# Two scalings of the probabilities moved behind the low part of k and a transpose copy

**Profile.** The page is one execution under the profiler, slowest core; times in us unless marked ns, Lnnn a source line. Parts: engine busy times, 40 slices in busy tenths (PEclk is TensorE's granted clock), DMA queues, the critical chain, the costliest instruction groups (busy, mean ns, idle before and its releaser), DMA issues.

```text
span 897.7 us, 18953 instructions
## 1 busy us (share of the span) xinstructions
PE 792.4 (88%) x5456; PEld 652.9 (73%) x5457; DVE 609.6 (68%) x1619; ACT 515.9 (57%) x1373; POOL 357.6 (40%) x399
## 2 busy tenths in 40 slices
PE   2647999999999999999999999996898799999994
PEld 1436667777777777766766776764897699999993
DVE  0367786787787787787787788775467366666663
ACT  1424776676576576477477567571656255555551
POOL 6751322325324424423423423424146345455544
PEclk9988999999999999999999999999799799999997
DMA  5526000401400400400401500664778788888883
GB/s 150 127 70 219 9 1 1 167 2 36 167 0 35 166 0 35 166 0 35 166 0 35 166 0 30 258 269 147 258 186 249 210 210 215 221 219 219 219 206 53
DMA packets 47012, 110.58 MB, mean 123 GB/s; under 512 B 6593, under 2 KB 34082, under 8 KB 39458
## 3 DMA queue, kind: packets, MB, share of 16 engines
q0 software_dynamic: 17248, 51.38, 21.4%
q1 hardware_dynamic: 29730, 58.79, 20.7%
HBM read 74.27 MB, written 36.05 MB: 123 GB/s over the span
## 4 chain that ended last, share of the span: by engine, by line
PE 58%; DVE 14%; issue 9%; ACT 7%; POOL 5%; DMA 4%; SPq 1%; DVEq 0%; POOLq 0%; ACTq 0%
PE bank L871 11%; PE bank L702 7%; PE sbank L682 7%; PE sbank L884 7%; PE bank L670 6%; PE bank L710 5%; ACT pr L990 5%; PE bank L661 5%; PE bank L693 4%; POOL g L453 4%; DVE pr L1430 3%; PE sbank L885 3%; DVE nmax L1416 3%; DMA xr<-routed_rows 2%; DVE kT L1249 2%
## 5 line engine op out<-in xcount | busy, mean ns | idle before, releaser
L503 POOL TENSOR_SCALAR pr<-pr,rinv 128x384 f32<-128x384 f32 x96 | 125.1, 1313 | 303.5 <-DVE rinv L1420 290.8
L990 ACT ACTIVATE pr<-sbank,nmax 128x384 f32<-128x384 f32 x288 | 165.1, 585 | 69.0 <-DVE nmax L1416 68.8
L532 POOL DMA_INDIRECT out<-yv,dst x62 | 99.1, 1598 | 119.6 <-DVE yv L1600 90.6
L1416 DVE TENSOR_REDUCE nmax<-sbank 128x2 f32<-128x768 f32 x144 | 133.3, 953 | 17.4 <-PE sbank L682 12.4
L693 PE MATMUL bank<-ident,pr 128*128 128x128 f32 x864 | 112.7, 276 | 18.7 <-DVE kT L1249 17.8
L1103 ACT ACTIVATE hg<-bank,bi_t 128x256 f32<-128x256 f32 x186 | 77.6, 475 | 87.4 <-PE bank L871 87.3
L693 PEld LDWEIGHTS bank<-ident,pr 128*128 128x128 f32 x864 | 96.2, 140 | 31.9 <-DVE kT L1249 28.6
L871 PE MATMUL bank<-xT,wu 128*128 128x256 f32 x930 | 116.5, 284 | 1.5 <-DMA wu<-up_parts 0.8
L871 PEld LDWEIGHTS bank<-xT,wu 128*128 128x128 f32 x930 | 111.0, 191 | 5.8 <-issue 3.6
L670 PE MATMUL bank<-xb,wq 128*128 128x384 f32 x480 | 111.3, 363 | 1.8 <-DVE xb L1233 1.5
L884 PE MATMUL sbank<-wd,hT 128*128 x372 | 111.5, 368 | 1.0 <-DVE yv L1597 0.8
(11 more groups left out here) (208 smaller groups left out, 1123.5 us busy)
## 6 DMA issues: line engine op xcount, KB each, us to landing
wu<-up_parts POOLq DMA_DIRECT2D x32, 1152.0 KB, 6.8
up_parts<-up SPq DMA_DIRECT2D x8, 1152.0 KB, 4.2
down_parts<-down SPq DMA_DIRECT2D x8, 1152.0 KB, 6.6
xr<-routed_rows SPq DMA_DIRECT2D x32, 258.0 KB, 3.1
wd<-down_parts SPq DMA_DIRECT2D x1, 5760.0 KB, 17.5
down<-in_WoT SPq DMA_DIRECT2D x8, 576.0 KB, 5.9
wd<-down_parts SPq DMA_DIRECT2D x1, 3456.0 KB, 11.3
up<-in_WiT SPq DMA_DIRECT2D x8, 384.0 KB, 3.5
```

Source lines behind the costliest of these rows:

```text
L503: pool.tensor_scalar(pr[p % 2][:, hd, 0, :], pr[p % 2][:, hd, 0, :], rinv[:, p % 2, 0, hd:hd + 1], None, ALU.mult).then_inc(p_norm, 1)
L990: act.activation(pr[p % 2][:, hd, m, :], sbank[:, half + hd, 0:SEQ], ACT.Exp, bias=nmax[:, p % 2, m, hd:hd + 1], accum_out=rsum[:, p % 2, ...
L1416: dve.tensor_reduce(nmax[:, p % 2, m, :], sbank[:, half:half + 2, 0:SEQ], AX_X, ALU.max, negate=True).then_inc(s_max, 1)
```

**Starting point.**

- median of 3 runs: 897.28 us (896.19 to 898.39)
- profiled execution's own time: 899.36 us
- its span: 897.7 us
- granted TensorE clock, mean: 0.975 of full speed
- TensorE matmul busy: 792.4 us (88%)
- VectorE busy: 609.6 us (68%)
- ScalarE busy: 515.9 us (57%)
- GpSimd busy: 357.6 us (40%)

**Task.**

```python
qkv = jnp.einsum('bpv,havn->bhapn', x, w_qkv)
q, k, v = (qkv[:, :, 0], qkv[:, :, 1], qkv[:, :, 2])
scores = jnp.einsum('bhqn,bhkn->bhqk', q, k) / scale
attn = jax.nn.softmax(scores, axis=-1)
out = jnp.einsum('bhqk,bhkn->bhqn', attn, v)
```

**Modification.** In VectorE's step the two scalings of block 1 of the next pair's probabilities (`scaled(b, p + 1, 1)`, one for each head) move from behind the row maximum of block 2 to behind the copy of the second transpose. The low part of k (`projected(b, p, 1)`) and the copy (`probs_copied(b)`) come in front of them; the routing work of steps 2, 4 and 5 stays behind them.

```diff
                     if scored:
                         inverted(b, p + 1, 1)
                         row_max(b, p + 1, 2)
-                        scaled(b, p + 1, 1)
                     if made:
                         projected(b, p, 1)
                     if not more and p == NPAIR - 3:
                         dve.engine_nop().then_inc(w_done, 1)
                     seen.passed()
                     probs_copied(b)
+                    if scored:
+                        scaled(b, p + 1, 1)
                     if route and p == 2:
                         route_rows(r)
                     elif route and p == 4:
```

**Forecast.** The prediction took TensorE to set the time in the attention loop. It set 8.9 us gained on waits for the low part of k against 8.9 us lost on late routing work: 897.3 us, range 891.5 to 902.

**Effect.** The kernel now needs 1.0% more time.

| | before | after |
|---|---|---|
| median of 3 runs | 897.28 us (896.19 to 898.39) | 908.49 us (903.18, 908.49, 908.55) |
| ratio of the times | | 1.0101 (95% interval 1.0067 to 1.0135) |
| profiled execution's own time, its span | 899.36 us, 897.7 us | 908.55 us, 906.8 us |
| granted TensorE clock, mean | 0.975 | 0.966 |
| TensorE, VectorE, ScalarE busy | 792.4, 609.6, 515.9 us | 800.4, 607.0, 516.1 us |

The kernel is about 1% slower, and its own runs lie apart: two at 908.5 us, one at 903.2 us.

A forecast was written before the change was run, and what follows sets the result against it.

The forecast's parts named there:

- forecast of no change: Whole kernel: 8.9 us lost against 8.9 us gained, 897.3 us; within 0.3% was given chance 0.43.
- the low part of k was TensorE's largest wait in the loop: Attention loop, second half of the transposes of the probabilities: TensorE waits 17.1 us in 43 waits for VectorE's part.
- a floor of 0.19 us: Shortest wait for the low part of k, while ScalarE copies the high part; 43 of them make 8.2 us.
- the even steps: Steps where the scalings only fill ScalarE's copy time of k's high part, so the wait stays at 0.19 us.
- 12 delays of 0.74 us: Normalised rows and expert counts, six times each, come 0.74 us later while TensorE waits: 8.9 us lost.
- the 8.9 us of waits for k: TensorE's waits for the low part of k: 17.1 us less 8.2 us of floors can be gained.
- The balance of 8.9 against 8.9: Over the kernel, 8.9 us lost on late routing work against 8.9 us gained on k: no change.
- the later scaling meets slack in the other steps: Elsewhere VectorE waits for TensorE or ScalarE before the next scores, so the later scaling was counted at no cost.
- the way to slower that was named: Behind the choice of experts, maxima 0.74 us late, exponentials follow, TensorE waits at third score block; seven delays, about 902 us.

**Why the forecast of no change was wrong.**

**Main cause.** In two of the six steps of a batch the scalings, moved behind the low part of k (the subtraction on VectorE that frees the bank of k) and the copy of a transpose, came to stand in front of routing work that TensorE was already waiting for: the normalised rows in step 2 and the masks for the expert counts in step 5. With the move made in step 2 alone a batch took 68.84 us instead of 68.23 and the kernel was 0.64% slower; with the move in step 5 alone a batch took 68.80 us and the kernel was 0.86% slower, part of it by the clock. With the move in steps 0, 1 and 3 alone the kernel was 0.31% faster (0.11 to 0.51%). So the loss is these two steps, and the rest of the change is a small gain. Of the 11.2 us by which the median rose, the order of the work makes about 5.5 (0.92 us in each of six batches) and falls of TensorE's clock behind the longer wait of step 5 about 4.7 (three falls in the profiled execution); the remaining 1 us was not traced.

**That the low part of k was TensorE's largest wait in the loop, with a floor of 0.19 us set by ScalarE's copy: right.** All 43 waits fell to the floor, 17.1 us in all became 8.3. One reading was off: the forecast put the floor down to the even steps, but step 0, an even one, waited 0.63 us. The total that it used is right all the same.

**That the routing work would come later and cost 12 delays of 0.74 us, 8.9 us: right in mechanism, a little large.** The two waits grew by 3.9 and 4.0 us, 0.66 us each time; alone, a delay costs 0.57 to 0.61 us of a batch.

**That the 8.9 us of waits for k would be gained: the step that failed.** The sum took waiting time for time. With the move made in steps 0, 1 and 3 alone the same 8.9 us of waits went, and a batch became only 0.40 us shorter. In the whole change, by TensorE's starts, a batch gained 0.41 us in steps 0, 1, 3 and 4, that is 2.5 us in six batches of the loop instead of 8.9. Where 0.62 us of wait went, in step 3, the step became 0.15 us shorter, since the banks behind it are copied out by ScalarE, which has the exponentials in between and kept its pace. With ScalarE's exponentials moved behind its copies (and the old order in steps 2 and 5), steps 0 and 3 did become 0.33 and 0.47 us shorter, though a wait for the tokens' low part then took most of it back. The balance of 8.9 against 8.9 was in truth about 2.5 gained against 8 lost: 0.92 us for each batch of 68.23 us, 5.5 us in six.

**Not in the forecast at all: TensorE's clock.** Behind the longer wait of step 5 the granted clock fell to half in three of five batches of the profiled execution. Such a batch took 70.7 us instead of 69.1, so 1.6 us each, 4.7 us in all. With four products that nobody reads put into that wait no profiled batch of the loop lost its clock, each took 69.0 us, and the kernel took 903.24 us, 4.3 us over the kernel before, with all five runs within 1.3 us. The three runs of the change can be read in the same way: 903.2 us is about what the order of the work alone would cost (897.3 + 5.5 = 902.8), and 908.5 us has three falls on top. Only one of the two runs at 908.5 us was profiled. For the other two runs this is inferred from their mean clocks, 0.968 and 0.972, and weakly: the five runs with the four products have mean clocks from 0.970 to 0.976 at nearly the same time.

**That the later scaling meets slack in the other steps: right for TensorE's waits as the change stands, but only because step 5 was changed too.** With the old order put back in steps 2 and 5, the scaling in step 4 made VectorE late for step 5, where the low part of k then came 0.4 us later and took back all that the steps before had gained (ratio 0.9993). With step 4 put back as well, the gain stayed. Of the way to slower that was named, through the choice of experts, the next maxima and the exponentials, the first link is real: in the changed kernel the maxima of step 5 start 1.75 us behind its first scores, 1.08 before. It isn't what made this change slow: TensorE's waits for the exponentials stayed as they were (2.5 us, 2.4 before), and step 4 and the wait for k in step 5 didn't grow.

**What to carry to other kernels.**

A wait that is taken away is worth the distance to the next limit, not its length: compare the start times of the engine that sets the end over whole steps, and look for what the next bank or buffer waits for. Before work is moved behind something, look at every place in which it lands, since the same line was harmless in steps 0, 1 and 3, stood in front of awaited work in steps 2 and 5, and in step 4 was harmless only as long as step 5 had the change too. And where TensorE's waits in one stretch grow, count a possible fall of its clock as a cost of its own, which comes in some batches and runs and not in others.

**What the runs showed of the hardware.**

TensorE's granted clock fell to half (1.2 GHz of 2.4) behind quite short pauses. Ahead of the fall TensorE had waited 1.16 us, made four small products of 24 columns, waited about 0.30 us again, and run the scores. The same pattern stood at the end of five batches of the loop, and behind three of them the clock fell (behind two of five with the move in step 5 alone); with the waits at 0.50 and 0.30 us, as in the kernel before, it fell behind none, and nor did it with a single wait of 0.86 us in step 2. But long waits aren't needed. With ScalarE's exponentials moved, it fell in one batch of five behind twelve products of 8 columns, the scores and one wait of 0.58 us; with the four products put in, it fell once behind the loop, after two waits of 0.19 us and twelve products of 8 columns. Other batches and runs with the same waits kept the clock, and what decides between them is not shown. In the first batch of the changed kernel the fall began while the next products already ran, cost them half their speed from 210.6 to 214.0 us, and 1.6 us of time.

The Trainium skill, "TensorE: Matmul & The Clock Gate", section "What's actually happening", says that the throttled state is the default and that activity releases it. The trace agrees on the activity: with four products of 0.97 us in all that nobody reads, put into the wait, the clock stayed at 1.00 in all five batches of the loop. The Trainium skill's section "HAM oscillation — how this bites in real kernels" of the same page describes falls behind waits for transfers between groups of products; here a wait of 1.16 us for another engine, with a second one of about 0.30 us behind it, was enough, in some batches.
